# Routing tokens to experts row tile by row tile, with four expert blocks known from the first six row tiles

## The chip, the core and the metric

The kernel runs on one core of a Trainium2 chip. The core has TensorE (PE, matrix products; its weight loads are listed apart as PEld), VectorE (DVE), ScalarE (ACT), GpSimd (POOL) and SyncE (SP), which issues transfers. Each runs its own list of instructions in order, and they meet at semaphores. The metric is the device time in microseconds of one execution, as the median of several.

## The reference

`x` is 1354 rows of 256, `adj` a 1354 x 1354 matrix. The block is one attention layer and one mixture of experts, both with a residual:

```python
x = x + attention(layernorm(x), bias 2 * adj)            # 1354 x 1354 scores, softmax, times v
xf = layernorm(x)
logits = xf @ router_w                                   # 8 experts
gate_vals, idx = jax.lax.top_k(logits, 2)
gates = jax.nn.softmax(gate_vals, axis=-1)
for e in range(8):
    h = jax.nn.relu(xf @ w1[e] + b1[e]) @ w2[e] + b2[e]  # 256 -> 1024 -> 256
    y = _layernorm(xf + h, gamma[e], beta[e])
    out = out + w[:, None] * y                           # w: the gate where idx is e, else 0
x = x + out
```

## The kernel before, in words

The rows are cut into `T` = 11 row tiles of 128 (the last has 74 rows). Attention goes over them one by one. For row tile t PE turns the exponentials (`turn_probs`, L522), makes the scores of tile t + 1 (`scores`, L512), and weighs the values (`weigh_high`, `weigh_low`, L530). ACT and DVE work one tile ahead and behind: DVE's `add_attention` (L801 to L821) finishes a tile (new x, logits, the two best experts, variance), POOL takes the inverse root (`rsqrt`, L1255), DVE's `norm_x` (L827) writes the normalised row tile, and SP stores it to `xf_rows` in DRAM. DVE's `take_scores` (L774 to L781) and ACT's `exponentials` (L1104) prepare the next `turn_probs`.

Then the tokens are sorted by expert, so that only the two chosen experts work on a token. The 2708 pairs of token and expert are laid out in `SLOT_TILES` = 29 expert tiles of 128 slots, each of one expert, padded where a block isn't full. Before, this is done once, after the last row tile (L874 to L933). DVE compares and sums, PE counts (`before` and `ones` times the membership matrix, L576 to L582), DVE makes one-hot rows in four steps (L918 to L924), and PE multiplies them (L590), which puts token and gate of every slot into PSUM. POOL and DVE turn that into tables: `slot_token`, `slot_row`, `slot_gate`, `tile_expert_i`.

An expert tile i then takes these steps. POOL gathers its 128 token rows from `xf_rows` (`gather`, L1286), PE turns them (`turn_x`, L606), ACT copies them (`take_xT`, L1160), PE multiplies with w1 (`layer1`, L617, 32 products), ACT adds the bias and applies relu (`take_h`, L1169) and makes the high part (`split_h`, L1176), DVE makes the low part (L986), and PE multiplies with w2 in high and low parts (`layer2`, L626, 24 products). ACT and DVE split the w2 of the expert (L1155, L977). DVE normalises (L944 to L965), with POOL's inverse root, and POOL adds the rows to `out` in DRAM with an accumulating indirect transfer (`add_rows`, L1305). One such add waits until the one before it has landed:

```python
pool.wait_ge(sum_added, 16 * i)
pool.wait_ge(index_ready, i + 1)
pool.wait_ge(y_ready, i + 1)
```

POOL's step i is `rsqrt(i - 2)`, `add_bias(i + 1)` (L1293, after `turn_x(i + 1)`), `gather(i + 3)`, `add_rows(i - 2)`. The order on every engine is the order in which its code is written. There is no scheduler.

## Time and profile before

| | us |
|---|---|
| median of 3 runs | 379.63 (379.53 to 381.08) |
| the profiled execution, its own time | 378.04 |
| its span, first to last instruction | 376.2 |
| PE busy in the span | 342.3 (91%) |
| DVE, ACT, POOL busy | 281.9, 223.1, 193.7 |

The page gives each engine's busy share, also in 40 slices of the span, and PEclk, the clock that TensorE was granted, in tenths of full speed. A timeline row has the start, the time taken, the engine, the line, what is written and read, and in brackets how long the engine stood idle before it and what ended that. "issue" there is time in which the profile shows nothing that the engine waited for. The median of the runs is 1.6 us above the profiled execution, whose own time is 1.8 us above its span.

### The profile page before, as it was taken

To read this page: it belongs to the slowest core of one execution; us is meant where nothing else is said; L and a number is where in the kernel's file an instruction comes from. 1 tells how busy PE (TensorE), PEld (TensorE's weight loads), DVE (VectorE), ACT (ScalarE), POOL (GpSimd) and SP (SyncE) were. 2 spreads that over 40 slices of the span, in tenths; PEclk is the share of its full clock that TensorE was granted. 3 is DMA by queue.
4 is the path that set the end of the run, shared out by engine and by line. 5 is a ranking of instruction groups with operands and counts; after the bars stand their busy time and mean duration, and the time that the engine had idled before them with its cause. 6 is when DMAs were issued, how large, how long until landed. Compare 5 with 4: busy or idle time off the path is not lost. (4 is left out here: it accounts for less than half of the span.)

```text
span 376.2 us, 9199 instructions
## 1 busy us (share of the span) xinstructions
PE 342.3 (91%) x2594; PEld 322.1 (86%) x2594; DVE 281.9 (75%) x821; ACT 223.1 (59%) x519; POOL 193.7 (51%) x278
## 2 busy tenths in 40 slices
PE   8999999999999845999999999999999999999930
PEld 4778899999999734799999999999999999999930
DVE  4655467777777669259989889889889889889870
ACT  4665544444444302088878887887887887887800
POOL 1192000000100001557988887887887877886842
PEclk9999999999999995599999999999999999999985
DMA  8999943333332105146677666666666676676212
GB/s 252 339 348 354 406 133 104 102 102 102 115 102 70 43 30 219 34 141 224 172 183 231 149 220 190 149 221 182 153 229 182 149 224 178 153 230 166 30 15 28
DMA packets 29567, 62.58 MB, mean 166 GB/s; under 512 B 2464, under 2 KB 19710, under 8 KB 29424
## 3 DMA queue, kind: packets, MB, share of 16 engines
q1 hardware_dynamic: 22912, 53.74, 43.5%
q0 software_dynamic: 5568, 7.61, 11.1%
q10 hardware_dynamic: 1072, 1.05, 0.9%
q8 instruction: 6, 0.10, 0.1%
q14 instruction: 9, 0.07, 0.1%
HBM read 55.69 MB, written 6.71 MB: 166 GB/s over the span
## 5 line engine op out<-in xcount | busy, mean ns | idle before, releaser
L617 PE MATMUL psum<-xT_slot,w_now 128*128 128x128 f32 x928 | 111.6, 279 | 2.9 <-ACT xT_slot L1160 1.7
L617 PEld LDWEIGHTS psum<-xT_slot,w_now 128*128 128x128 f32 x928 | 107.2, 194 | 8.1 <-issue 4.8
L1255 POOL TENSOR_TENSOR rstd<-var,minus_half 128x1 f32<-128x1 f32 x40 | 55.6, 1390 | 94.9 <-DVE var L821 93.3
L1169 ACT ACTIVATE hT_sb<-psum,b_tiles 128x128 f32<-128x128 f32 x232 | 65.8, 366 | 30.2 <-PE psum L617 16.8
L1293 POOL TENSOR_TENSOR xb_slot<-x_slot,norm_sb 128x256 f32 (+1 forms) x29 | 47.7, 1645 | 5.9 <-PE psum L606 5.8
L1305 POOL DMA_INDIRECT out<-y_out,row_now x29 | 47.8, 1650 | 5.5 <-issue 5.5
L1286 POOL DMA_INDIRECT x_slot<-xf_rows,token_now x27 | 36.1, 1338 | 7.7 <-DVE y_out L965 7.3
L977 DVE TENSOR_TENSOR w_lo_even<-w_sb,w_hi_even 128x1024 fp32r<-128x1024 f32 x30 | 37.1, 1238 | 0.5 <-issue 0.5
L626 PE MATMUL psum<-w_hi_even,h_hi_even 128*128 128x256 f32 x120 | 35.1, 293 | 2.0 <-DVE h_lo_even L986 2.0
L1155 ACT ACTIVATE w_hi_even<-w_sb 128x2048 fp32r x15 | 28.7, 1912 | 11.7 <-POOL tile_expert_i L1275 5.1
L961 DVE SCALAR_TENSOR_TENSOR y_mid<-y_mid,rstd,norm_sb 128x256 f32<-128x256 f32 x29 | 21.7, 748 | 18.0 <-POOL rstd L1255 18.0
L977 DVE TENSOR_TENSOR w_lo_odd<-w_sb,w_hi_odd 128x1024 fp32r<-128x1024 f32 x28 | 34.1, 1219 | 1.3 <-ACT w_hi_odd L1155 1.3
L626 PE MATMUL psum<-w_lo_even,h_hi_even 128*128 128x256 f32 x120 | 33.9, 282 | 0.0
L626 PE MATMUL psum<-w_hi_even,h_lo_even 128*128 128x256 f32 x120 | 33.9, 282 | 0.0
L626 PE MATMUL psum<-w_hi_odd,h_hi_odd 128*128 128x256 f32 x112 | 32.8, 293 | 0.0
L626 PE MATMUL psum<-w_lo_odd,h_hi_odd 128*128 128x256 f32 x112 | 31.6, 282 | 0.0
L626 PE MATMUL psum<-w_hi_odd,h_lo_odd 128*128 128x256 f32 x112 | 31.6, 282 | 0.0
L1104 ACT ACTIVATE prob<-adj_sb,neg_max 128x512 f32<-128x512 f32 (+1 forms) x33 | 21.8, 663 | 14.9 <-DVE neg_max L781 14.9
L1155 ACT ACTIVATE w_hi_odd<-w_sb 128x2048 fp32r x14 | 26.8, 1913 | 5.7 <-PE psum L626 3.4
L1112 ACT ACTIVATE pT_hi<-psum 128x512 fp32r<-128x512 f32 (+2 forms) x44 | 16.7, 465 | 16.5 <-PE psum L522 16.5
L1210 POOL TENSOR_TENSOR held_pool<-minus_half 128x1 f32<-128x1 f32 x56 | 13.9, 248 | 22.4 <-DMA out<-y_out,row_now 15.7
L512 PE MATMUL psum<-k_hi,q_hi 128*128 128x512 f32 (+1 forms) x66 | 25.1, 381 | 0.0
(185 smaller groups left out, 811.2 us busy)
## 6 DMA issues: line engine op xcount, KB each, us to landing
w_now<-w SPq DMA_DIRECT2D x29, 1024.0 KB, 5.2
w_sb<-w SPq DMA_DIRECT2D x8, 1024.0 KB, 12.0
adj_sb<-adj SPq DMA_DIRECT2D x10, 677.0 KB, 4.3
norm_sb<-norm_rows SPq DMA_DIRECT2D x1, 3072.0 KB, 16.8
out<-x_res SPq DMA_DIRECT2D x11, 128.0 KB
xf_rows<-xf_now SPq DMA_DIRECT2D x10, 128.0 KB
x_res<-x SPq DMA_DIRECT2D x3, 256.0 KB, 5.1
wqk_sb<-wqk ACTq DMA_DIRECT2D x1, 516.0 KB, 4.0
```

Source lines behind the costliest of these rows:

```text
L512: m = pe.matmul(psum[:, b, 0:kn], q[:, c, :], k[:, c, k0:k0 + kn], start=(c == 0 and j == 0), stop=(c == DC - 1 and j == 2))
L617: m = pe.matmul(psum[:, 2 * u + b, f * P:(f + 1) * P], w1_now[:, u, c, at:at + P], xT_slot[:, c, :], start=(c == 0), stop=(c == DC - 1))
L626: m = pe.matmul(psum[:, 4 + 2 * u, 0:D], h[u][:, c, :], w[u][:, c, :], start=(c == 0 and j == 0), stop=(c == FC - 1 and j == 2))
L961: dve.scalar_tensor_tensor(y_mid[:], y_mid[:], rstd2[:, 0:1], row(norm_sb[:, bass.ds(e, 1), 2, :]), ALU.mult, ALU.add).then_inc(y_step, 1)
L977: m = dve.tensor_tensor(w2_lo[u][:, cs, :].rearrange("p c d -> p (c d)"), w2_sb[:, bass.ds(e, 1), cs, :].rearrange("p e c d -> p (e c d)") ...
L1104: act.activation(prob[:, k0:k0 + kn], adj_sb[:, u, k0:k0 + kn], ACT.Exp, bias=neg_max[:, 0:1], scale=-1.0, accum_out=part_sum[:, b:b + 1]) ...
L1155: act.activation(w2_hi[u][:], w2_sb[:, bass.ds(e, 1)].rearrange("p e c d -> p (e c) d"), ACT.Copy)\
L1169: m = act.activation(hT_sb[:, c * P:(c + 1) * P], psum[:, 2 * u + b, f * P:(f + 1) * P], ACT.Relu, bias=bias[:, c:c + 1])
L1255: pool.tensor_tensor(rstd2[:], var2[:], minus_half[:, 0:1], ALU.pow).then_inc(done, 1)
L1286: pool.indirect_dma_start(x_slot[:, u], None, xf_dram, bass.IndirectOffsetOnAxis(ap=tokens, axis=0))\
L1293: pool.tensor_tensor(xb_slot[:, bass.ds(i % XB_RING, 1), :], x_slot[:, u:u + 1], norm_sb[:, bass.ds(e, 1), 0, :], ALU.add).then_inc(xb_rea ...
L1305: pool.indirect_dma_start(out, bass.IndirectOffsetOnAxis(ap=row_now[u][:, 0:1], axis=0), y_out[:, u], None, compute_op=ALU.add).then_inc(s ...
```

## The change

Routing moves into the attention loop, one row tile behind it. For each row tile POOL finds the members (`find_members`, 4 operations), PE ranks them with three small products (`rank_tile`, bfloat16, 8 columns), ACT copies the ranks from PSUM (`take_rank`), POOL works out the slot of each of the two pairs of a token (`find_slots`, 5 operations), ACT and DVE make the gates (`exp_gap`, `find_gates`), and POOL writes 8 bytes (token number and gate) per pair into a slot table in DRAM (`store_slots`, 2 indirect transfers). Each expert has room for 11 blocks of 128 slots in that table, and SP fills the table at the start. The one-hot products, their DVE work and the bias product are gone; b1 is loaded turned by the host and indexed by the expert.

After six row tiles at least four blocks of 128 slots are full. `list_units(0)` on DVE finds which, POOL reads them from the table (`read_table`), PE turns the part (`turn_table`) and DVE copies it (`take_slots`). These four are the first expert tiles, and they gather from a second copy of the first six row tiles, `xf_early`. The other 25 are listed by `list_units(1)` after the last row tile. The number of expert tiles stays 29. Buffers of the expert stage now lie over others: `w1_now` over the queries and keys, so that the first w1 transfers wait for the last scores and not for the end of attention.

The loops over the row tiles on SP, DVE, ACT and POOL are written out; PE's runs over tiles 2 to 5 and is written out behind. So are the first expert tiles (PE's loop starts at tile 6 and not 2).

The order on PE at the end of attention, before. The first row is the last product of the last row tile; `member`, `blk_hot`, `row_hot` and `b_rows` belong to routing, and L606 and L617 are the first expert tile.

```order
L530 MATMUL psum<-v_hi,pT_lo 128x264 x11
L576 MATMUL psum<-member,before 128x88
...
L582 MATMUL psum<-member,ones 128x8 x11
L590 MATMUL psum<-blk_hot,row_hot 128x90 x22
L598 MATMUL psum<-expert_hot,b_rows 128x29 x8
L606 MATMUL psum<-ident,x_slot 128x128 x2
L415 MATMUL psum<-ident 128x512
L617 MATMUL psum<-xT_slot,w_now 128x128 x16
```

The same place in the changed kernel. L640 and L651 turn the rows of expert tiles 0 and 1, L662 is `layer1`, and L593 to L600 rank the last row tile.

```order
L640 MATMUL psum<-ident,x_slot 128x128 x2
L561 MATMUL psum<-v_hi,pT_lo 128x264 x11
L651 MATMUL psum<-ident,x_slot 128x128 x2
L662 MATMUL psum<-xT_slot,w_now 128x128 x16
L593 MATMUL psum<-member,before 128x8
L596 MATMUL psum<-members,ones 128x8
L597 MATMUL psum<-expert_base,ones 128x8
L600 MATMUL psum<-members,ones 128x8
L662 MATMUL psum<-xT_slot,w_now 128x128 x16
```

Nothing of routing stands any more between the last attention product and the first `layer1`; the last rank stands between the first `layer1` and the second.

POOL in the changed kernel, from the end of attention to the second early gather. In the kernel before, POOL has only the L1255 row once per row tile here. L1335 to L1346 are `find_slots` of row tile 9, L1354 its two scatters, L1376 and L1378 `add_bias(0)`, L1368 to L1371 `gather(2)`, and L1323 and L1326 `find_members` of row tile 10.

```order
L1335 TENSOR_TENSOR slot_pick<-hot,rank 128x16
...
L1346 CAST slot_i<-slot_pick 128x2
L1354 DMA slots<-ent,slot_i 13568x2 x2
L1376 TENSOR_LOAD tile_expert_i
L1376 ISA x2
L1378 ISA
L1378 TENSOR_TENSOR xb_slot<-x_slot,norm_sb 128x256
L1368 COPY token_now_144<-slot_row 128x1
L1267 TENSOR_TENSOR held_pool<-minus_half 128x1
L1371 DMA x_slot<-xf_early,token_now_144 128x256
L1323 TENSOR_SCALAR hot<-expert_no,best_at 128x8 x2
L1326 TENSOR_TENSOR member<-hot 74x8
```

The member row of the last row tile, for which PE's L593 above waits, is behind two scatters, a bias and a gather.

DVE at the end of attention, before and then changed. L801 and L803 begin `add_attention` of the last row tile, L827 and L829 are `norm_x` of the one before it, and L977 (then L1008) splits w2.

```order
L794 RECIPROCAL row_inv<-row_sum 128x1
L827 TENSOR_SCALAR xf_now<-x_res,moments_92,rstd_94 128x256
L829 TENSOR_SCALAR best<-top,rstd_94 128x2
L801 SCALAR_TENSOR_TENSOR logit<-psum,row_inv,x_logit 128x8
L803 SCALAR_TENSOR_TENSOR x_res<-psum,row_inv,x_res 128x256
```

```order
L900 TENSOR_TENSOR ent<-gate_e,ent 128x1
L973 TENSOR_LOAD tile_expert_i
L973 ISA x2
L1008 ISA
L1008 TENSOR_TENSOR w_lo_even<-w_sb,w_hi_even 128x1024
L1008 ISA
L1008 TENSOR_TENSOR w_lo_even<-w_sb,w_hi_even 128x1024
L861 SCALAR_TENSOR_TENSOR logit<-psum,row_inv,x_logit 128x8
L863 SCALAR_TENSOR_TENSOR x_res<-psum,row_inv,x_res 128x256
```

The last `add_attention` now stands behind both halves of the first w2 split.

The diff, cut to its core:

```diff
+    EARLY = 4
+    EARLY_TILES = 6
+    UNITS = [(0, EARLY), (EARLY, SLOT_TILES)]
...
+    xf_early = nc.dram_tensor("xf_early", (EARLY_TILES * P, D), F32, kind="Internal").ap()
+    slots = nc.dram_tensor("slots", (BLOCKS * P, 2), F32, kind="Internal").ap()
...
             sp.wait_ge(experts_ready, 1)
-            sp.wait_ge(pv_done, T)
+            sp.wait_ge(q_ready, T)
+            sp.wait_ge(s_done, SB * T)
             load_w1(0, 0)
             load_w1(1, 1)
...
+            def rank_tile(t, first=False, count=False):
+
+                pe.wait_ge(member_ready, t + 1)
+                pe.matmul(psum[:, 7, 0:E], before[:], row(member[:, bass.ds(t, 1), :]), start=True, stop=False)
+                if not first:
+                    pe.wait_ge(members_ready, t)
+                pe.matmul(psum[:, 7, 0:E], ones[:], row(members[:, bass.ds(t, 1), :]), start=False, stop=False)
+                m = pe.matmul(psum[:, 7, 0:E], ones[0:1, :], expert_base[:], start=False, stop=True)
+                if count:
+                    pe.wait_ge(members_ready, t + 1)
+                    m = pe.matmul(psum[:, 7, E:2 * E], ones[:], members[:, t + 1, :], start=True, stop=True)
+                m.then_inc(rank_done, 1)
...
+            def turn_table(stage):
+
+                a, b = UNITS[stage]
+                pe.wait_ge(table_read[stage], 16)
+                for c in range(2):
+                    at = BANK // 4 * (1 + c)
+                    m = pe.transpose(psum[:, 7, at:at + b - a], tab[stage][0:b - a, :, c], ident[0:b - a, 0:b - a])
+                m.then_inc(table_turned, 1)
...
+                pe.wait_ge(rank_taken, t - 1)
+                rank_tile(t - 1)
                 weigh_low(t)
...
+            for t in range(EARLY_TILES, T):
+                turn_probs(t)
+                if t + 1 < T:
+                    scores(t + 1)
+                pe.wait_ge(x1_ready, t)
+                if t == EARLY_TILES + 2:
+                    pe.wait_ge(rank_taken, t - 1)
+                    turn_table(0)
+                weigh_high(t)
+                if t != EARLY_TILES + 2:
+                    pe.wait_ge(rank_taken, t - 1)
+                    rank_tile(t - 1, count=(t == EARLY_TILES))
+                if t == T - 1:
+                    pe.wait_ge(x_gathered[0], 16)
+                    for c in range(DC):
+                        m = pe.transpose(psum[:, 0, c * P:(c + 1) * P], x_slot[:, 0, c * P:(c + 1) * P], ident[:])
+                    m.then_inc(xT_done, 1)
+                weigh_low(t)
+                if t == EARLY_TILES + 2:
+                    pe.wait_ge(slots_ready, 1)
+                    rank_tile(t - 1)
...
-            pe.wait_ge(slots_ready, 2)
-            turn_x(0, 0)
-            keep_busy(1)
+            turn_x(1, 1)
             layer1(0, 0)
-            turn_x(1, 1)
-            pe.wait_ge(b1_ready, 1)
+            pe.wait_ge(rank_taken, T - 1)
+            rank_tile(T - 1, count=True)
             layer1(1, 1)
             turn_x(2, 0)
             layer2(0, 0)
-            with pe.Fori(2, SLOT_TILES - 2, 2) as i:
+            layer1(2, 0)
+            turn_x(3, 1)
+            pe.wait_ge(x1_ready, T)
+            layer2(1, 1)
+            pe.wait_ge(rank_taken, T)
+            turn_table(1)
+            layer1(3, 1)
+            layer2(2, 0)
+            turn_x(4, 0)
+            layer2(3, 1)
+            layer1(4, 0)
+            turn_x(5, 1)
+            layer1(5, 1)
+            turn_x(6, 0)
+            layer2(4, 0)
+            with pe.Fori(6, SLOT_TILES - 2, 2) as i:
...
+                if t > 0:
+                    dve.wait_ge(xf_stored, 16 * (t + 1))
+                    dve.wait_ge(xf_early_stored, 16 * min(t, EARLY_TILES))
                 dve.wait_ge(rstd2_ready, t + 1)
...
+            def find_gates(t):
+
...
+            def list_units(stage):
...
+                dve.wait_ge(rank_taken, tiles)
...
+                link(dve.tensor_tensor(tile_cmp[:], rank[:, tiles - 1, E:2 * E].unsqueeze(2).broadcast_to((P, E, T)),
+                                       edges[:, stage:stage + 1, :].broadcast_to((P, E, T)), ALU.is_gt))
+                link(dve.tensor_reduce(tiles_of[:], tile_cmp[:], AX.X, ALU.add))
...
+                dve.tensor_scalar(col_i[:, stage:stage + 1], col_f[:], part[:, 0:1], None, ALU.add).then_inc(columns_ready, 1)
...
+                link(dve.tensor_tensor(expert_cmp[:, 0:units], tile_no[:, 0:units].unsqueeze(2).broadcast_to(shape),
...
+                dve.tensor_scalar(tile_expert_i[:, a:b], expert_f[:, 0:units], -1.0, None, ALU.add).then_inc(experts_ready, 1)
+                if not stage:
+                    link(dve.tensor_scalar(used[:], block_start[:], -1.0, float(EARLY), ALU.mult, ALU.add))
+                    link(dve.scalar_tensor_tensor(used[:], used[:], 0.0, tiles_of[:], ALU.max, ALU.min))
+                    link(dve.tensor_tensor(expert_blocks[:, 1, :], expert_blocks[:, 0, :], used[:], ALU.add))
...
+            for t in range(1, T):
+                add_attention(t - 1)
+                take_probs(t)
+                norm_x(t - 1)
+                if t + 1 < T:
+                    take_scores(t + 1, (t + 1) % 2)
+                if t + 2 < T:
+                    take_q(t + 2)
+                if t < T - 1:
+                    find_gates(t - 1)
+                if t == EARLY_TILES:
+                    list_units(0)
+                if t == EARLY_TILES + 2:
+                    take_slots(0)
...
-            step(0, 0, finish=False)
+            dve.wait_ge(s_done, SB * T)
+            find_gates(T - 2)
+            e = expert_of(0)
+            split_w2(0, 0, e, 0)
+            split_w2(0, 0, e, 1)
+            add_attention(T - 1)
+            norm_x(T - 1)
+            split_h(0, 0, 0)
+            find_gates(T - 1)
+            split_h(0, 0, 1)
+            list_units(1)
+            dve.wait_ge(pv_done, T)
             step(1, 1, finish=False)
             step(2, 0, first=True)
+            take_slots(1)
             step(3, 1, first=True)
...
+            for t in range(1, T - 1):
+                take_probs(t)
+                if t + 2 < T:
+                    act.wait_ge(s_done, SB * (t + 2))
+                    take_q(t + 2)
+                exp_gap(t - 1)
+                act.wait_ge(inv_ready, t + 1)
+                exponentials(t + 1, (t + 1) % 2)
+                take_rank(t - 1)
...
+                if first and i == 0:
+                    exp_gap(T - 1)
+                    take_rank(T - 1)
...
+            def find_members(t):
...
+                pool.wait_ge(best_ready, t + 1)
+                for k in range(K):
+                    m = pool.tensor_scalar(hot[:, t, k, :], expert_no[:], best_at[:, t, k:k + 1], None, ALU.is_equal)
+                m.then_inc(hot_ready, 1)
+                pool.wait_ge(hot_ready, t + 1)
+                pool.tensor_tensor(member[0:rows, t, :], hot[0:rows, t, 0, :], hot[0:rows, t, 1, :], ALU.add)\
...
+            def find_slots(t):
+
+                pool.wait_ge(rank_taken, t + 1)
+                pool.tensor_tensor(slot_pick[:], hot[:, t], rank[:, t, 0:E].unsqueeze(1).broadcast_to((P, K, E)), ALU.mult)\
+                    .then_inc(slot_step, 1)
...
+                    pool.tensor_tensor(slot_pick[:, :, 0:n], slot_pick[:, :, 0:n], slot_pick[:, :, n:2 * n], ALU.add)\
...
+                pool.tensor_copy(slot_i[:, t, :], slot_pick[:, :, 0]).then_inc(slot_step, 1)
...
+            def store_slots(t):
+
+                rows = TAIL if t == T - 1 else P
+                pool.wait_ge(slot_step, 5 * t + 5)
+                pool.wait_ge(gate_ready, t + 1)
+                for k in range(K):
+                    pool.indirect_dma_start(slots, bass.IndirectOffsetOnAxis(ap=slot_i[0:rows, t, k:k + 1], axis=0),
+                                            ent[0:rows, t, k, :], None).then_inc(slot_stored, 16)
...
+            def read_table(stage, tiles):
...
+                pool.wait_ge(columns_ready, stage + 1)
+                pool.wait_ge(slot_stored, 16 * K * tiles)
+                pool.indirect_dma_start(tab[stage][0:b - a].rearrange("u p c -> u (p c)"), None,
+                                        slots.rearrange("(b p) c -> b (p c)", p=P),
+                                        bass.IndirectOffsetOnAxis(ap=col_i[0:b - a, stage:stage + 1], axis=0))\
+                    .then_inc(table_read[stage], 16)
...
+            pool.wait_ge(table_ready, 16)
...
+            for t in range(T - 1):
+                find_members(t)
+                rsqrt(t, moments2_ready, rstd2_ready)
+                if t == EARLY_TILES + 2:
+                    pool.wait_ge(slots_ready, 1)
+                    pool.wait_ge(xf_early_stored, 16 * EARLY_TILES)
+                    gather(0, 0, xf_early)
+                    gather(1, 1, xf_early)
+                if t > 0:
+                    find_slots(t - 1)
+                    if t > EARLY_TILES:
+                        pool.wait_ge(table_read[0], 16)
+                    store_slots(t - 1)
+                if t == EARLY_TILES:
+                    read_table(0, EARLY_TILES)
+            find_slots(T - 2)
+            store_slots(T - 2)
+            pool.wait_ge(norm_loaded, 16)
+            add_bias(0, 0)
+            gather(2, 0, xf_early)
+            find_members(T - 1)
+            rsqrt(T - 1, moments2_ready, rstd2_ready)
+            find_slots(T - 1)
+            store_slots(T - 1)
+            add_bias(1, 1)
+            gather(3, 1, xf_early)
+            read_table(1, T)
+            add_bias(2, 0)
             pool.wait_ge(x1_stored, 16 * (T + 1))
+            rsqrt(0, y_moments, y_rstd)
+            add_rows(0, 0, True)
+            pool.wait_ge(xf_stored, 16 * (T + 1))
             pool.wait_ge(slots_ready, 2)
-            step(2, 0, first=True)
+            gather(4, 0, xf_dram)
+            add_bias(3, 1)
+            gather(5, 1, xf_dram)
             step(3, 1)
```

## Rows read from the trace of the kernel before

**Rows 1.** The page: busy us, share of the span, instructions of each engine.

```profile
PE 342.3 (91%) x2594; PEld 322.1 (86%) x2594; DVE 281.9 (75%) x821; ACT 223.1 (59%) x519; POOL 193.7 (51%) x278
```

**Rows 2.** Stretch, length, then PE, PEld, DVE, ACT, POOL busy; clock, DMA share, GB/s.

```profile
140.00:145.00 5.00, 0.05 (x1) 0.05 (x1) 4.69 (x16) 1.59 (x1) 1.82 (x5) 0.50 0.04 11
```

**Rows 3.** Timeline of attention, row tiles 8 to 10: start, us taken, engine, line.

```profile
109.91 1.37 PE L522 MATMUL psum<-ident,prob 128*128 128x128 f32 x11
...
111.73 0.55 POOL L1255 TENSOR_TENSOR rstd<-var,minus_half 128x1 f32<-128x1 f32 x1 [8.18 <-DVE var L821]
...
113.75 0.39 DVE L827 TENSOR_SCALAR xf_now<-x_res,moments,rstd 128x256 f32<-128x256 f32 x1
...
117.26 0.71 ACT L1104 ACTIVATE prob<-adj_sb,neg_max 128x512 f32<-128x512 f32 x1
...
118.85 1.37 PE L522 MATMUL psum<-ident,prob 128*128 128x128 f32 x11
119.05 0.23 DVE L801 SCALAR_TENSOR_TENSOR logit<-psum,row_inv,x_logit 128x8 f32<-128x8 f32 x1 [2.27 <-PE psum L530]
...
120.33 0.17 DVE L818 TENSOR_SCALAR best_at<-top_at 128x2 f32<-128x2 uint32 x1
...
124.84 0.69 DVE L774 CUSTOM_DVE_ANT_0 adj_sb<-psum,adj_sb 128x512 f32<-128x512 f32 x1 [1.63 <-issue]
```

**Rows 4.** Timeline of the last attention product and of routing.

```profile
133.41 1.50 PE L530 MATMUL psum<-v_hi,pT_lo 128*128 128x264 f32 x11
...
137.44 0.42 PE L582 MATMUL psum<-member,ones 128*128 128x8 bf16 x11
...
139.39 0.24 DVE L894 TENSOR_TENSOR tile_cmp<-psum,tile_edges 128x88 f32<-128x88 f32 x1
...
140.46 0.40 DVE L898 TENSOR_TENSOR expert_cmp<-tile_no,block_start 128x232 f32<-128x232 f32 x1
```

**Rows 5.** Timeline of the first expert tiles.

```profile
152.38 1.26 POOL L1286 DMA_INDIRECT x_slot<-xf_rows,slot_token  x1 [9.38 <-DVE slot_gate L933]
153.94 0.96 POOL L1286 DMA_INDIRECT x_slot<-xf_rows,slot_token  x1 [0.30 <-issue]
...
155.56 0.66 PE L606 MATMUL psum<-ident,x_slot 128*128 128x128 f32 x2 [0.86 <-DMA x_slot<-xf_rows,slot_token]
...
156.43 1.23 POOL L1293 TENSOR_TENSOR xb_slot<-x_slot,norm_sb 128x256 f32<-128x256 f32 x1 [1.53 <-PE psum L606]
...
157.73 0.19 POOL L1283 COPY token_now<-slot_token 128x1 int32<-128x1 int32 x1
158.00 0.19 POOL L1210 TENSOR_TENSOR held_pool<-minus_half 128x1 f32<-128x1 f32 x1
...
160.87 1.14 ACT L1169 ACTIVATE hT_sb<-psum,b_tiles 128x128 f32<-128x128 f32 x4 [4.16 <-PE psum L617]
...
163.32 1.75 DVE L977 TENSOR_TENSOR w_lo_even<-w_sb,w_hi_even 128x1024 fp32r<-128x1024 f32 x1
164.05 1.06 POOL L1283 COPY token_now<-slot_token 128x1 int32<-128x1 int32 x1
...
164.91 1.92 ACT L1155 ACTIVATE w_hi_odd<-w_sb 128x2048 fp32r x1
164.99 0.68 DVE L986 TENSOR_TENSOR h_lo_even<-hT_sb,h_hi_even 128x512 fp32r<-128x512 f32 x1
```

**Rows 6.** Timeline of the expert stage: turn and layer1 on PE, adds on POOL.

```profile
186.92 0.38 PE L606 MATMUL psum<-ident,x_slot 128*128 128x128 f32 x2
...
190.01 3.74 PE L617 MATMUL psum<-xT_slot,w_now 128*128 128x128 f32 x32
...
192.69 1.63 POOL L1305 DMA_INDIRECT out<-y_out,row_now  x1 [0.23 <-issue]
...
347.61 1.64 POOL L1305 DMA_INDIRECT out<-y_out,row_now  x1 [0.17 <-issue]
...
352.88 2.37 POOL L1305 DMA_INDIRECT out<-y_out,row_now  x1 [0.21 <-issue]
```

468 lines of the change are left out of this document (202 added, 266 removed).

## The prediction

> **What bounds the kernel now.** I read the page first, then busy time by stretch, then the timelines of attention, of the seam and of the expert stage. On the page PE is busy 91% of the span [rows 1], so at most some 34 us are idle, and the question is where they lie. The stretches show it: from 140 to 145 us PE works 0.05 of 5 us while DVE works 4.69, and the clock stands at 0.50, the lower level of 1.2 GHz [rows 2]. That is routing. The last attention product ends at 133.41 + 1.50 = 134.9 [rows 4], and the first operation of an expert tile, its turn, starts at 155.56 [rows 5]. So the seam is worth some 20 us, and the change is aimed at it.
>
> Two more limits matter. In attention PE is full: one row tile every 118.85 - 109.91 = 8.94 us, and DVE has 2.27 us of idle time before the next tile [rows 3]. In the expert stage the adds to `out` come at 192.69 (that of tile 2, counted from 0) and at 347.61 (that of tile 24), 7.04 us apart [rows 6]. They wait for each other, so whatever the seam gives back shows as an earlier add of tile 2. I therefore compute that one number: when tile 2 is added. From there on I take 7.04 us per tile and the same tail, since the expert loop is the same work.
>
> **A. Attention gets longer.** Nine ranks of three products: eleven such products take 0.42 us [rows 4], so a rank is 0.11, with its waits I take 0.15, 1.3 in all (bounds 1.0 and 2.7). `find_gates` and POOL's work per tile are hidden: DVE has 2.27 idle, and POOL has stood idle 8.18 before its one operation [rows 3]. Behind `find_members` (0.9) the inverse root moves from 112.3 to some 113.2, `norm_x` asks for it at 113.75. `list_units(0)` is not hidden. It has 13 linked operations, 0.27 each by (140.46 - 139.39) / 4 [rows 4], with the rest 3.7 us. It waits for the rank that ACT copies only behind the exponentials, so it begins where the next tile's work would (119.05), and all of it delays the next `take_scores`. The exponentials are some 1.6 ahead of PE (117.26 against 118.85 [rows 3]), so PE waits 2.2. The end of DVE's loop goes, with the 1.63 of nothing at 124.84 [rows 3]; most of it was hidden, I take 0.4 back (0 to 1.6). Sum 1.3 + 2.2 - 0.4 = 3.1: attention ends at 138.0.
>
> **B. The first layer.** ACT copies the rank of tile 9, splits w2 (1.92) and copies two turned tiles (0.4 each), so the first `layer1` runs 139.9 to 143.7 at full clock (3.74 for its 32 products at 190.01 [rows 6]). Its w1 left when the last scores were done and is long there.
>
> **C. PE waits for the last rank.** The member row of row tile 10 is behind POOL's queue. Prices by [rows 5]: a small operation with its handover 0.27 (157.73 to 158.00), hence `find_members` 0.9 and `find_slots` 1.5; an indirect transfer 1.56 until the next may start and 0.96 for the second, so `store_slots` 2.5; a gather with its copies 1.8; a bias 1.2. The trace has no transfer of 8-byte rows. From both sides: 1.9 a pair (2 x 0.96) and 4.7 (2 x 2.37, the costliest add of [rows 6]); I take 2.5, as these are plain transfers of 128 rows too. POOL starts with row tile 8 at 120.50 + 3.2 = 123.7 [rows 3]. Tile 8: 0.9 + 0.6 (root) + 2 x 1.8 (early gathers) + 1.5 + 2.5 = 9.1, more than a row tile has, 132.8. Tile 9: 5.5, 138.3. Then slots and stores of tile 9 at 4.0, 0.8 more for a w2 split of DVE beside them, 143.1; bias 1.2, gather 1.8, members 0.9: 147.0. PE has been free since 143.7, so it stands 3.5, and the second `layer1` ends at 151.0.
>
> **D. The ladder on DVE.** Root 0.6, `norm_x` and gap 0.6, ACT's exponential and rank 0.5: 148.7. ACT's relu 1.14 and split 0.63, DVE's low part 0.7: 151.2. `list_units(1)` 11 x 0.27 + 0.3 = 3.3: 154.5, where `step(1)` starts; 0.6 + 2 x 1.2 + 2 x 0.7 = 4.4: 158.9. `step(2)` with moments, finish and `take_slots`: 0.6 + 1.8 + 1.2 + 1.1 + 0.7 + 1.2 + 0.7 + 0.4 = 7.7: 166.6. Only then may POOL gather tile 4. Its rows are turned 0.5 + 3.2 + 0.3 later (152.38 to 155.56 [rows 5]) at 170.6. The table itself is read by 160, so it isn't late. POOL does bias 3 and gather 5 meanwhile, root 1 at 172.2, and DVE, which waits for it inside `step(3)`, finishes row, low parts and split 3.7 later, 175.9. PE stands again, some 5 us, until `layer2(3)`, 2.8 (between the turn's end at 187.3 and 190.01 lies one [rows 6]), then `layer1(4)`, 3.8, and the turn of tile 5, 0.4: 182.9. From a turn to its add it takes 192.69 + 0.3 - 187.3 = 5.7, of which POOL's own backlog was 0.6 [rows 6]: 5.1, so 188.0. The sums take each operation with its end, though the next starts about 0.06 before, some 20 times on this path: 186.8.
>
> **Sum.** 192.7 - 186.8 = 5.9 us earlier. Against the profiled execution's own 378.0 that is 372.1, and the median of the runs stands 1.6 above it: 373.7. With the cheap scatter, rank and loop end it is 370, with the dear ones (three pairs at 2.2 more) and a clock that falls during the two stands 378.
>
> **A rule that speaks against it.** POOL's copy took 1.06 us at 164.05 beside DVE's w2 split of 1.75, and 0.19 at 157.73 without it [rows 5]. The Trainium skill ("SBUF — State Buffer", section "Who interferes with whom") says that the two share ports under an exclusive lock, and a DVE operation with two SBUF inputs and a POOL operation that reads SBUF block each other wholly. This row agrees. By that rule each of POOL's new small operations in the seam would wait out a split, where my sum has one such wait.
>
> **Rivals.**
> 1. The stands vanish. POOL's queue is short enough for the last rank, and the root of tile 1 is there when DVE asks. For it: POOL is idle in 49% of the span [rows 1]. Against it: the queue above, longer than a row tile at tile 8. Price: 3.5 less, and half of the 5: 367.7. Chance 0.2.
> 2. POOL and DVE block each other in the seam (the rows at 163.32 and 164.05 in [rows 5]). Six more waits of 0.87 (1.06 - 0.19) on the path, since some 18 of POOL's operations lie beside splits and low parts: 373.7 + 5.2 = 378.9. Chance 0.14.
> 3. The change doesn't do what it says: the early tiles run in the seam, but the second table comes so late that PE waits behind tile 3 for what it won. From the chain in D: about 6 us more between last member row and `take_slots`. 380. Chance 0.07.
> 4. Slower: POOL becomes the bound of attention. Per row tile it has 0.9 + 0.6 + 1.5 = 3.0 and a pair of scatters. It decides once a pair costs over 5.9, since a tile has 8.94; at 6.5 it eats the gain. At 7.3 a pair, ten tiles stretch by 1.4 each: 373.7 + 14 = 388. For it: an 8-byte row has no price in this trace. Against it: no issue on POOL here costs over 2.37 [rows 6]. Chance 0.08.
>
> **How the numbers follow.** Forecast 0.48, with its own range of 370 to 378; the rivals above; 0.03 for what I name nowhere. The measurement of this kernel tells 0.5%, 1.9 us, from no change. Faster than that (under 377.7) are nearly all of the forecast, rival 1 and under half of rival 2: 0.73. Within it, the rest of rivals 2 and 3: 0.13. Slower 0.14. The range for 8 in 10 goes from 367.5, which leaves out part of rival 1, to 380, which leaves out rival 4 and little more.
>
> **What would show it.** In the changed trace, attention's last product should end at 138 (136 to 140), with one row tile near 11 us after `list_units(0)`. L1354 on POOL should come in pairs of 2.5 us. The first `layer1` should start near 140, and PE should stand 3 to 4 us at the rank between the first two, released by POOL. It should stand again before `layer2` of tile 3, released by DVE. The clock should stay at 1.00 from 130 to 170 but for a dip. The add of tile 2 should be issued near 187, and the adds after it 7.04 apart. The prediction is wrong if the adds come in another rhythm, if the row tiles before `list_units(0)` are longer than 9.2, or if the early tiles are complete before 170 and the gain is above 10.

## The result and the profile after

The changed kernel takes 385.1 us (median of 4 runs, 382.0 to 386.2) against 379.9 for the kernel before on the same chip (4 runs, 379.5 to 381.1). The ratio is 1.0139, with a 95% interval of 1.0101 to 1.0177. Ratios here and below leave out an execution more than 1.5% above the fastest of its kernel. I had forecast 373.7 with a range of 367.5 to 380: the kernel became slower where I said faster, and the time lies outside the range. The profiled execution took 386.2 with a span of 384.4; before it was 378.0 and 376.2.

The number I had worked out was the time at which tile 2 is added to `out`. It is read on POOL, in the timeline of the changed kernel (start, us taken, engine, line, operation, and in brackets the idle time before it and who ended it). The same rows show what POOL does with the slot table:

```profile
112.98 1.10 POOL L1354 DMA_INDIRECT slots<-ent,slot_i  x1 [0.53 <-POOL slot_i L1346]
114.38 0.96 POOL L1354 DMA_INDIRECT slots<-ent,slot_i  x1 [0.30 <-issue]
119.69 0.95 POOL L1362 DMA_INDIRECT tab<-slots,col_i  x1 [4.34 <-DMA slots<-ent,slot_i]
...
121.80 0.57 POOL L1316 TENSOR_TENSOR rstd<-var,minus_half 128x1 f32<-128x1 f32 x1
...
160.61 1.35 POOL L1354 DMA_INDIRECT slots<-ent,slot_i  x1 [0.30 <-issue]
...
168.60 1.72 POOL L1362 DMA_INDIRECT tab<-slots,col_i  x1 [3.37 <-DMA slots<-ent,slot_i]
...
171.18 0.58 POOL L1316 TENSOR_TENSOR rstd<-var,minus_half 128x1 f32<-128x1 f32 x1
...
199.56 1.62 POOL L1390 DMA_INDIRECT out<-y_out,row_now  x1 [0.53 <-issue]
...
346.84 1.61 POOL L1390 DMA_INDIRECT out<-y_out,row_now  x1 [0.23 <-issue]
```

The add of tile 2 comes at 199.56, not at 186.8, and 6.9 us later than before [rows 6]. Behind it the rhythm is the old one: (346.84 - 199.56) / 21 = 7.01 us per tile. So what made the kernel slower lies ahead of 199.56, as the prediction assumed, and I follow PE through it:

```profile
105.20 1.37 PE L553 MATMUL psum<-ident,prob 128*128 128x128 f32 x11
...
114.85 1.81 PE L553 MATMUL psum<-ident,prob 128*128 128x128 f32 x11 [0.18 <-ACT prob L1148]
...
122.10 0.37 PE L609 MATMUL psum<-ident,tab 4*128 4x4 f32 x2 [1.74 <-DMA tab<-slots,col_i]
...
126.79 1.42 PE L553 MATMUL psum<-ident,prob 128*128 128x128 f32 x11
...
137.82 2.17 PE L553 MATMUL psum<-ident,prob 128*128 128x128 f32 x11 [1.52 <-ACT prob L1148]
140.76 1.22 PE L561 MATMUL psum<-v_hi,pT_hi 128*128 128x264 f32 x4 [0.78 <-ACT pT_hi L1156]
...
146.18 1.57 PE L561 MATMUL psum<-v_hi,pT_lo 128*128 128x264 f32 x11
...
149.32 3.84 PE L662 MATMUL psum<-xT_slot,w_now 128*128 128x128 f32 x32 [1.35 <-ACT xT_slot L1211]
154.86 0.17 PE L593 MATMUL psum<-member,before 128*128 128x8 bf16 x1 [1.70 <-POOL member L1326]
...
155.15 5.44 PE L662 MATMUL psum<-xT_slot,w_now 128*128 128x128 f32 x32
...
173.49 0.39 PE L609 MATMUL psum<-ident,tab 25*128 25x25 f32 x2 [2.23 <-DMA tab<-slots,col_i]
...
185.25 0.55 PE L671 MATMUL psum<-w_hi_odd,h_hi_odd 128*128 128x256 f32 x1 [4.53 <-DVE h_lo_odd L1017]
...
193.90 0.38 PE L651 MATMUL psum<-ident,x_slot 128*128 128x128 f32 x2
```

The last attention product ends at 146.18 + 1.57 = 147.8; before it was 134.9 [rows 4], and the forecast was 138.0. Taking the differences of the turns' starts (L553 here, L522 before) from both traces, the 12.8 us come from: a start of attention 1.9 later (40.34 against 38.42); six row tiles that are 0.38 longer each, 2.3; the row tile that starts at 105.20, 0.7; the one from 114.85 to 126.79, 3.0; the one from 126.79 to 137.82, 1.8; and the last one, 3.1, most of it at the low clock. About 1 us of the later start is not shown to be the change's. Over all profiles, attention starts at 39.6 to 40.3 where the clock falls to 0.50 near 13 us; that happened in this execution and also, at 39.6, in one of the kernel before with a load split. Where the clock does not fall there, the variants of the changed kernel start it at 38.9 to 39.3 (39.8 with more filling products at the start).

Between 137 and 200 PE then stands eight times. The stretches (length, busy us of PE, PEld, DVE, ACT, POOL, granted clock, DMA share, GB/s) show what that does to the clock, which before had one long valley [rows 2] and now has three:

```profile
130.00:140.00 10.00, 8.42 (x58) 7.11 (x56) 5.36 (x34) 2.33 (x8) 6.89 (x18) 0.94 0.70 259
140.00:150.00 10.00, 7.89 (x46) 7.54 (x47) 3.66 (x11) 4.35 (x9) 6.26 (x15) 0.71 0.11 36
150.00:160.00 10.00, 8.30 (x62) 8.10 (x61) 6.12 (x27) 5.49 (x13) 7.40 (x16) 0.83 0.23 50
160.00:170.00 10.00, 9.24 (x81) 9.05 (x80) 8.82 (x20) 8.78 (x24) 5.99 (x7) 1.00 0.73 217
170.00:180.00 10.00, 7.77 (x67) 7.56 (x66) 6.06 (x14) 5.19 (x11) 7.65 (x13) 1.00 0.48 132
180.00:190.00 10.00, 5.47 (x29) 5.27 (x28) 7.00 (x14) 2.81 (x3) 7.62 (x10) 0.66 0.44 137
```

The second `layer1` shows what the low clock costs: 5.44 us at 155.15 for the 32 products that take 3.84 at 149.32. What held PE is read on DVE and on the queue of SP (no idle times stand there):

```profile
104.66 0.25 DVE L917 TENSOR_TENSOR tile_cmp<-rank,edges 128x88 f32<-128x88 f32 x1 [1.48 <-ACT rank L1168]
...
122.51 0.41 DVE L888 TENSOR_SCALAR xf_now<-x_res,moments,rstd 128x256 f32<-128x256 f32 x1 [3.30 <-POOL rstd L1316]
...
134.61 0.69 DVE L834 CUSTOM_DVE_ANT_0 adj_sb<-psum,adj_sb 128x512 f32<-128x512 f32 x1 [3.42 <-issue]
...
151.43 0.22 DVE L861 SCALAR_TENSOR_TENSOR logit<-psum,row_inv,x_logit 128x8 f32<-128x8 f32 x1
...
172.32 0.48 DVE L996 SCALAR_TENSOR_TENSOR y_mid<-y_mid,rstd,norm_sb 128x256 f32<-128x256 f32 x1 [2.82 <-POOL rstd L1316]
...
181.60 0.78 DVE L996 SCALAR_TENSOR_TENSOR y_mid<-y_mid,rstd,norm_sb 128x256 f32<-128x256 f32 x1 [3.08 <-POOL rstd L1316]
```

```profile
111.98 0.43 SPq L409 DMA_DIRECT2D adj_sb<-adj  x1
...
123.31 0.29 SPq L409 DMA_DIRECT2D adj_sb<-adj  x1
```

I read the chain from 112.98 on. POOL issues the two scatters of row tile 5 until 115.34. Next in its queue is the read of the first table, which waits until the scatters have landed: it stands 4.34 us, until 119.69. Behind it in the same queue are the members and the root of row tile 7, so the root comes at 121.80. DVE stands 3.30 for it. SP stores what DVE makes and only then issues the last adjacency load, at 123.31. DVE's scores for the last row tile start at 134.61, after 3.42 of idle time that the profile calls issue, since it shows no releaser. ACT's exponentials follow, PE stands 1.52 and 0.78, and the clock is at 0.50 from 139 to 145, while the last products run. PE itself has stood 1.74 for the table at 122.10, in front of a full row tile. The chain is read from the order of the queues and from these rows; which of its links are worth anything the experiments tell.

### The profile page after: what moved, and what is told of

Its sections match the earlier page's. It is cut to its first block and busy times, and to the rows that moved or that the text cites. A ratio compares the mean times of both kernels' runs of the same rounds, so it can differ in the third digit from the quotient of the medians.

```text
span 384.4 us, 9158 instructions
## 1 busy us (share of the span) xinstructions
PE 342.8 (89%) x2571; PEld 320.5 (83%) x2571; DVE 278.1 (72%) x848; ACT 224.9 (58%) x540; POOL 238.6 (62%) x405
## 5 line engine op out<-in xcount | busy, mean ns | idle before, releaser
L662 PE MATMUL psum<-xT_slot,w_now 128*128 128x128 f32 x928 | 112.5, 280 | 6.0 <-ACT xT_slot L1211 5.1
L662 PEld LDWEIGHTS psum<-xT_slot,w_now 128*128 128x128 f32 x928 | 107.5, 194 | 10.7 <-ACT xT_slot L1211 6.7
L1220 ACT ACTIVATE hT_sb<-psum,b1T 128x128 f32<-128x128 f32 x232 | 65.7, 366 | 46.5 <-PE psum L662 30.3
L1316 POOL TENSOR_TENSOR rstd<-var,minus_half 128x1 f32<-128x1 f32 x40 | 53.8, 1345 | 0.5 <-DVE var L987 0.4
L1390 POOL DMA_INDIRECT out<-y_out,row_now x29 | 48.6, 1675 | 6.7 <-issue 6.7
L1378 POOL TENSOR_TENSOR xb_slot<-x_slot,norm_sb 128x256 f32 (+1 forms) x29 | 41.8, 1441 | 6.4 <-PE psum L651 6.3
L1008 DVE TENSOR_TENSOR w_lo_even<-w_sb,w_hi_even 128x1024 fp32r<-128x1024 f32 x30 | 37.0, 1237 | 5.3 <-ACT w_hi_even L1206 5.3
L996 DVE SCALAR_TENSOR_TENSOR y_mid<-y_mid,rstd,norm_sb 128x256 f32<-128x256 f32 x29 | 20.9, 721 | 24.1 <-POOL rstd L1316 24.1
L1371 POOL DMA_INDIRECT x_slot<-xf_rows,token_now x25 | 32.8, 1313 | 7.9 <-DVE y_out L1000 7.4
L1008 DVE TENSOR_TENSOR w_lo_odd<-w_sb,w_hi_odd 128x1024 fp32r<-128x1024 f32 x28 | 34.2, 1221 | 0.3 <-issue 0.3
L1323 POOL TENSOR_SCALAR hot<-expert_no,best_at 128x8 f32<-128x8 f32 x22 | 6.6, 311 | 40.3 <-DVE best_at L878 40.2
L1354 POOL DMA_INDIRECT slots<-ent,slot_i x22 | 24.7, 1122 | 10.2 <-issue 5.7
```

What stands on the lines that cost most here:

```text
L662: m = pe.matmul(psum[:, 2 * u + b, f * P:(f + 1) * P], w1_now[:, u, c, at:at + P], xT_slot[:, u, c, :], start=(c == 0), stop=(c == DC - 1))
L1008: m = dve.tensor_tensor(w2_lo[u][:, cs, :].rearrange("p c d -> p (c d)"), w2_sb[:, bass.ds(e, 1), cs, :].rearrange("p e c d -> p (e c d)") ...
L1220: m = act.activation(hT_sb[:, c * P:(c + 1) * P], psum[:, 2 * u + b, f * P:(f + 1) * P], ACT.Relu, bias=bias[:, c:c + 1])
L1316: pool.tensor_tensor(rstd2[:], var2[:], minus_half[:, 0:1], ALU.pow).then_inc(done, 1)
L1354: pool.indirect_dma_start(slots, bass.IndirectOffsetOnAxis(ap=slot_i[0:rows, t, k:k + 1], axis=0), ent[0:rows, t, k, :], None).then_inc(sl ...
L1371: pool.indirect_dma_start(x_slot[:, u], None, table, bass.IndirectOffsetOnAxis(ap=token_now[u][:, 0:1], axis=0))\
```

## The experiments

All kernels were timed beside the kernel before, whose median was 378.4 to 379.9 in these jobs. Times of variants are medians; single runs of the changed kernel and its variants scatter by 2 us to each side, those of the kernel before by 1, and the mean clock of a run varies with them (0.956 to 0.973 over the four of the changed kernel). So I read 1 us or less as nothing. The changed kernel was timed in the job with 379.9, the variants in jobs with 378.4 to 379.8; against 385.1, a difference of medians therefore shows about 1 us too much, and the ratios are the fairer measure. The changed kernel has 1.0139.

**Four edits, each alone.** The first theory was that of the chain above: waits that hang on each other, with the first table's trip as the root.

First, POOL reads the table behind the root:

```diff
                 rsqrt(t, moments2_ready, rstd2_ready)
+                if t == EARLY_TILES + 1:
+                    read_table(0, EARLY_TILES)
...
-                if t == EARLY_TILES:
-                    read_table(0, EARLY_TILES)
```

> The changed kernel with POOL's read of the first table moved behind find_members and the root of row tile 7. In the changed kernel POOL stands 4.34 us before this read (119.69), the root of tile 7 comes 122.4, DVE stands 3.30 for it, the store and with it the last adjacency load leave at 123.31, DVE stands 3.42 and PE 1.52 + 0.78, and the clock is at 0.50 from 139 to 145. Theory of the chain: all of this goes, attention ends 4 to 5 us earlier and the kernel takes 380 to 381. Rival, the next wait takes over: PE already stands 1.74 for the table and the seam waits for POOL anyway, so less than 1 us is won: 384 to 385.

Measured: 387.1 (383.3 to 389.1), ratio 1.0225 (1.0175 to 1.0275). No gain, and perhaps a loss. In its profile the load did leave earlier (118.50), and attention ended at 142.9. But PE still stood 1.47 for the table, the clock fell behind that stand (0.55 from 122 to 124), and the row tile took 13.2 us for 11.9. That execution was the fastest of the four; what the other three met isn't recorded. The run with all edits, below, shows one way in which it can be worse.

Second, the last adjacency load in two:

```diff
-                sp.dma_start(adj_sb[0:rows, ...], adj[...])
+                sp.dma_start(adj_sb[0:64, ...], adj[t * P:t * P + 64, :])
+                sp.dma_start(adj_sb[64:rows, ...], adj[t * P + 64:..., :])
```

> The changed kernel with the last row tile's adjacency rows loaded by two transfers, of 64 and of 10 rows, in place of one of 74. The one of 74 takes 9.2 us from issue to landing at 54 GB/s and a DMA share of 0.13, the others of 128 rows 4.5. Theory: the shape of the transfer decides, DVE's stand of 3.42 before the last scores goes though the load still leaves at 123.31, PE's 1.52 + 0.78 and the low clock go too, 381. Rival: the wait is an issue wait of DVE with another cause (the load has long landed), and nothing changes: 385.

Measured: 381.6 (380.5 to 385.0), ratio 1.0078 (1.0049 to 1.0107). 3.5 us won by the medians, 2.3 by the ratios. The load left almost as late, at 122.26, but DVE's last scores begin without idle time:

```profile
129.94 0.68 DVE L838 CUSTOM_DVE_ANT_0 adj_sb<-psum,adj_sb 128x512 f32<-128x512 f32 x1
```

In the changed kernel this transfer of 74 rows runs at a DMA share of 0.12 to 0.16 once the other transfers are through, and DVE's scores begin 11.3 us after its issue (123.31 to 134.61). Its packets run from 124.29 to 134.08, 1.9 at a time; in this run those of the two transfers run from 123.61 to 125.74, 12.5 at a time. The 9.2 us of the expectation belong to the first two loads of 128 rows, issued at 6.6 and 7.1 us. The share is the column ahead of the last:

```profile
129.00:130.00 1.00, 1.00 (x6) 0.82 (x5) 1.00 (x2) 0.75 (x3) 0.92 (x4) 1.00 0.20 59
130.00:131.00 1.00, 1.00 (x7) 0.81 (x6) 1.00 (x6) 0.00 (x0) 0.76 (x3) 1.00 0.12 43
131.00:132.00 1.00, 1.00 (x10) 1.00 (x9) 0.20 (x2) 0.20 (x1) 0.90 (x3) 1.00 0.16 58
```

A share of 0.12 is two of sixteen engines. The Trainium skill ("DMA: Bandwidth & Descriptors", section "Why a DMA increments its semaphore by 16 and not by 1") says that such a transfer uses the largest number of engines up to 16 that divides its slowest dimension: 2 for 74 rows, 16 for 64, 10 for 10. The share of the last transfer and the packets of both kernels agree with it.

Attention ended at 141.9, 5.8 earlier, but in this profile the add of tile 2 came only 3.1 earlier, at 196.44. The rest stood here, in the run's PE timeline, where it had been 1.70:

```profile
152.29 0.17 PE L597 MATMUL psum<-member,before 128*128 128x8 bf16 x1 [5.00 <-POOL member L1330]
```

Third, the last row tile first: DVE adds its attention ahead of the w2 split, POOL finds its members ahead of bias 0 and gather 2.

```diff
+            add_attention(T - 1)
             split_w2(0, 0, e, 0)
             split_w2(0, 0, e, 1)
-            add_attention(T - 1)
             norm_x(T - 1)
...
             store_slots(T - 2)
+            find_members(T - 1)
+            rsqrt(T - 1, moments2_ready, rstd2_ready)
             pool.wait_ge(norm_loaded, 16)
             add_bias(0, 0)
             gather(2, 0, xf_early)
-            find_members(T - 1)
-            rsqrt(T - 1, moments2_ready, rstd2_ready)
```

> The changed kernel with two orders changed in the seam: DVE adds the attention of row tile 10 ahead of the first w2 split (it starts at 151.43, though its product is done at 147.8), and POOL finds its members ahead of bias 0 and gather 2. Theory of the chain: PE's stand of 1.70 before the last rank goes, and the clock's fall to 0.50 from 155 to 159 with it, about 3 us: 382. Rival: POOL and DVE are held by the later stands (2.23 for the second table, 4.53 for the low part of h), which give the same time whatever happens before: 385.

Measured: 383.8 (380.9 to 385.0), ratio 1.0111 (1.0078 to 1.0144), 1.3 won, on the edge of what can be told and between theory and rival. The stand for the rank went, and one of 1.99 for the gather of tile 2 took its place.

Fourth, the roots of expert tiles 0 and 1 go ahead of what waits in POOL's queue:

```diff
             gather(3, 1, xf_early)
-            read_table(1, T)
             add_bias(2, 0)
-            pool.wait_ge(x1_stored, 16 * (T + 1))
             rsqrt(0, y_moments, y_rstd)
+            read_table(1, T)
+            pool.wait_ge(x1_stored, 16 * (T + 1))
...
             gather(4, 0, xf_dram)
+            rsqrt(1, y_moments, y_rstd)
             add_bias(3, 1)
```

> The changed kernel with POOL's roots of expert tiles 0 and 1 moved ahead: root 0 and bias 2 ahead of the second table's read, root 1 ahead of bias 3 and gather 5. DVE stands 2.82 for root 0 and 3.08 for root 1, PE 4.53 behind the second, and the clock is at 0.50 from 185 to 190. Theory of the chain: DVE starts the low parts of tiles 2 and 3 two to three us earlier, PE's 4.53 falls to 1 or 2 and the clock's fall goes: 4 to 5 us won, 380 to 381. Rival: the second table's landing (PE stands 2.23 for it) and take_slots set the time of tile 4, and only 1 us is won: 384.

Measured: 382.2 (380.1 to 385.9), ratio 1.0065 (1.003 to 1.01), 2.9 won, again between theory and rival. PE's 4.53 fell to 1.81; its stand for the second table was 3.19 here.

**All four, and the place of the first turn.**

> The changed kernel with all four edits of the runs before: first table's read behind the root of row tile 7, the last adjacency load in two transfers, the last row tile ahead of the w2 split and of bias 0, roots 0 and 1 ahead. Alone they gave medians of 387.1, 381.6, 383.8 and 382.2 against 385.1. Theory of the chain (each removed wait uncovers the next, and together the uncovered ones go too): in the run with the adjacency edit PE's wait for the last rank grew from 1.70 to 5.00 us, which the third edit takes away, so together they give more than their sum of 3.5 + 1.3 + 2.9: about 376, under the kernel before. Rival (the second table sets the time of tile 4 whatever comes before): 380.

Measured: 382.3 (379.2 to 385.0), ratio 1.0079 (1.0041 to 1.0116), the same ratio as with the load alone. The rival was nearer, for a reason that neither theory had. In this run's PE timeline the first table came like this:

```profile
123.16 0.37 PE L613 MATMUL psum<-ident,tab 4*128 4x4 f32 x2 [3.97 <-DMA tab<-slots,col_i]
```

POOL had issued the read at 118.65, earlier than in the changed kernel, and the table was there 4.5 us later, against 2.4 there. In front of a row tile's high products PE takes that spread in full. POOL too has to wait, since it may not scatter again before the read has landed. So I moved only the turn:

```diff
-                    turn_table(0)
                 weigh_high(t)
+                if t == EARLY_TILES + 2:
+                    turn_table(0)
```

> As the run before, and PE turns the first table behind the high products of row tile 8, 3 us later. Theory of the chain: PE's stand of 1.1 to 1.7 us for the table goes, and with it the chance that the clock falls there; 1.5 us less than the run before. Rival: what PE wins in attention it loses at the last rank or at the second table, same time as the run before.

Measured: 378.0 (376.2 to 381.8), ratio 1.0004 (0.997 to 1.0038): 4.2 won by one moved line by the medians, 2.8 by the ratios, about as much as by the four edits together. PE's row in this run has no idle time (in the two runs of the seam below whose table took 4.3 and 4.5 us, 1.2 us of the stand were left at this place too):

```profile
121.53 0.40 PE L613 MATMUL psum<-ident,tab 4*128 4x4 f32 x2
```

Then ACT's first split went behind its two copies:

```diff
-            split_w2(0, 0, expert_of(0))
             take_xT(0, bank=0)
             take_xT(1)
+            split_w2(0, 0, expert_of(0))
```

> As the run before, and ACT copies the two first turned tiles ahead of its first w2 split (1.91 us). Theory: PE's stand of 1.35 before the first layer goes, 1 us less. Rival: it only lengthens the stand at the last rank, no change.

Measured: 377.1 (375.0 to 379.3), ratio 0.9967 (0.9939 to 0.9995). PE's 1.33 before the first `layer1` went, 0.9 us won, which can't be told from nothing.

**Does the turn do it alone, and the attention edits without the seam's?**

> The changed kernel with one edit: PE turns the first table behind the high products of row tile 8 in place of ahead of them, 3.1 us later. With the four other edits this edit gave 378.0 for 382.3. Theory of the table's round trip: PE stands for scatter, read and landing in front of a full row tile (1.74 us in the profile of the changed kernel, 3.97 in that of the four edits), and what follows, DVE's late scores and the fall of the clock, hangs on it; alone the edit wins 3 to 4 us, 381 to 382. Rival: alone it wins nothing, since the last adjacency load still leaves late at 123.3 and PE stands for that one (1.52 + 0.78): 384 to 385.

Measured: 384.8 (383.4 to 385.3, three executions; a fourth took 849), ratio 1.0164 (1.013 to 1.0198): nothing, as the rival said. PE did not stand for the table, but then stood 1.44 at the next rank until DVE had taken the turned table, and 1.86 at the last row tile for the late load.

> The changed kernel with two edits: the last adjacency load in two transfers, and the first table turned behind the high products of row tile 8. Alone they gave 381.6 and 385.1, against 385.1. Theory: each hides a wait of the same row tiles (the late load, and the stand for the table with its spread of landings from 2.4 to 4.5 us), together 380. Rival: what the turn wins was seen only in the kernel where POOL's read stands behind the root, and here the two give no more than the load alone, 381.6.

Measured: 382.8 (380.3 to 383.8), ratio 1.0083 (1.0047 to 1.0118): no more than the load alone, as the rival said.

> The changed kernel with the three edits of attention alone: the first table's read behind the root of row tile 7, its turn on PE behind the high products of tile 8, the last adjacency load in two transfers. Attention then ends near 140 as in the kernel with all edits, for 147.8. Theory: the seam gives back most of it, since PE's wait for the last rank grew from 1.70 to 5.00 where the load alone was mended: 380 to 381.5. Rival: the seam just follows, 378, and the seam's own edits were worth nothing.

Measured: 381.3 (381.1 to 382.3), ratio 1.0076 (1.0047 to 1.0106). The load alone had given 1.0078, so the two edits of the table add nothing that can be told here. Attention ended at 140.3 in this run, 7.4 us earlier than in the changed kernel, and the add of tile 2 came 5.0 earlier:

```profile
150.68 0.17 PE L597 MATMUL psum<-member,before 128*128 128x8 bf16 x1 [5.00 <-POOL member L1331]
...
194.60 1.62 POOL L1395 DMA_INDIRECT out<-y_out,row_now  x1 [0.53 <-issue]
```

So a third of what is mended in attention is given back in the seam at once, and the kernel is still slower than the one before, with an attention that ends 2.3 behind my forecast. The seam's own edits are worth another 4 us (381.3 to 377.1, 1.0076 to 0.9967).

**Controls.** The kernel before, with the load in two:

> The kernel before, with only its last adjacency load in two transfers of 64 and 10 rows. There DVE stands 1.63 us before the last scores and PE 0.78. Theory that the load's shape decides in both kernels: attention ends up to 1 us earlier and the kernel takes 378 to 379, 0 to 1 less. Rival: attention is bound by PE there and nothing moves.

Measured: 378.8 (377.6 to 380.6), ratio 1.0008 (0.9984 to 1.0032): nothing. From the first turn to the last product attention was 0.7 shorter in its profile (95.8 for 96.5), and none of that arrived. There the load leaves early enough, at 114.73 in the kernel before. The slow transfer is old; the change made it late.

The start of the program:

```diff
-            keep_busy(2)
+            keep_busy(3)
...
-            dve.memset(member[64:P, T - 1, :], 0.0)
...
             dve.tensor_scalar(ident[:], ...).then_inc(consts, 1)
+            dve.memset(member[64:P, T - 1, :], 0.0)
```

> The fastest kernel so far (all edits, 377.1) with three in place of two filling products at the start and the memset of the member rows behind the identity. In six of eight profiles of the changed kernel and its variants PE stands 0.2 to 0.6 us before the first turn and 0.2 to 0.75 for the router, in most of them the clock is at 0.50 around 13 us, and attention starts 0.5 to 1.9 us later than before. Theory: the stands start the fall, filling them keeps the clock, attention starts at 38.9 and 0.5 to 1 us is won. Rival: the extra product delays the first turn by what it saves, no change.

Measured: 377.7 (376.5 to 380.5), ratio 0.9977 (0.9948 to 1.0005), and attention still began at 39.8. The clock did not fall at the start, but the filling products delay the first turn from 5.40 to 6.96, and nothing is won. What makes the clock fall near 13 us in some executions and not in others I have not settled.

**The seam: what is its bound?**

First the last row tile to the front on POOL, on DVE and, not shown, on ACT, whose copy of the rank goes ahead of its split of h:

```diff
+            find_members(T - 1)
+            rsqrt(T - 1, moments2_ready, rstd2_ready)
             find_slots(T - 2)
             store_slots(T - 2)
-            find_members(T - 1)
-            rsqrt(T - 1, moments2_ready, rstd2_ready)
...
+            norm_x(T - 1)
             split_w2(0, 0, e, 0)
             split_w2(0, 0, e, 1)
-            norm_x(T - 1)
```

> The fastest kernel so far (all edits, 377.1) with the last row tile first in the seam: POOL finds its members and root ahead of slots and scatters of row tile 9, DVE makes its normed rows ahead of the w2 split, ACT copies its rank ahead of its split of h. Theory of the chain (the second table's round trip, from the last member row to PE's turn at 168.07, sets tile 4): member row 3.5 us earlier at 143.9, last scatters some 2 us earlier, PE's stand of 2.64 for the rank gone, 1 to 2 us won, 375 to 376. Rival: the table read waits for POOL's own queue of gathers, nothing is won, 377.

Measured: 380.8 (376.3 to 385.0), ratio 1.0002 (0.9969 to 1.0035), no better than the kernel it started from (377.1, 0.9967); by the ratios it is 1.3 us worse, and the intervals overlap. The rank's stand went and this came in its place:

```profile
155.92 0.69 PE L656 MATMUL psum<-ident,x_slot 128*128 128x128 f32 x2 [6.71 <-DMA x_slot<-xf_early,token_now]
```

Gather 2 now stood behind the slots and scatters of row tile 9 in POOL's queue, and in the stretch from 150 to 160 the clock was 0.56.

Then PE's second turn later:

```diff
-            turn_table(1)
             layer1(3, 1)
             layer2(2, 0)
+            turn_table(1)
             turn_x(4, 0)
```

> As the run before, and PE turns the second table behind layer1 of tile 3 and layer2 of tile 2 in place of ahead of them. Theory: PE fills its stand of 1.62 for the table with 6.5 us of products, but take_slots and with it the gather of tile 4 come later by up to 5; PE then stands at the turn of tile 4, so 0 to 1 us won against the run before. Rival: the later turn costs what it saves, 1 us lost.

Measured: 384.0 (382.5 to 384.8), ratio 1.0122 (1.009 to 1.0155), worse by 3 to 4.5 more: PE stood 4.05 at the turn of tile 4 and 3.82 before `layer2` of tile 3.

Then more cover, with the calls of the seam written out for six tiles. Not shown: the last row tile stays ahead as in the run with 380.8, POOL gathers tiles 0 and 1 ahead of the members of row tile 9, and tiles 2 and 3 ahead of the scatters of row tiles 9 and 10:

```diff
-    EARLY = 4
-    EARLY_TILES = 6
+    EARLY = 6
+    EARLY_TILES = 7
...
             turn_x(5, 1)
+            turn_table(1)
             layer2(3, 1)
             layer1(5, 1)
```

> Six full blocks, known from seven row tiles, in place of four from six, on top of the edits of the fastest kernel so far (377.1). Two more early tiles give PE some 13 us of products (2 x 6.66) while the second table makes its trip; POOL gathers tiles 2 and 3 ahead of the scatters of row tiles 9 and 10, tile 4 behind them. Theory (a), the second table's trip of some 27 us behind attention's end is the bound of the seam: PE's stands of 1.62 for the table and those behind it (1.81, 1.38) go, layer1 runs without a gap from 141, the add of tile 2 comes near 185, 7 earlier: 371 to 373. Theory (b), POOL's queue and the clock are the bound: PE stands for gathers in place of for the table, 376 to 378.

Measured: 377.9 (376.7 to 383.3), ratio 0.996 (0.9942 to 0.9979). Theory (a), that the second table's trip is the bound, falls: PE doesn't stand for that table any more, yet nothing is won over the best kernel with four tiles. Cover and order changed together here, so this run doesn't price the cover by itself. PE stands for gathers at the turns of tiles 2, 4 and 5, and DVE for roots, all out of POOL's queue:

```profile
152.25 0.69 PE L656 MATMUL psum<-ident,x_slot 128*128 128x128 f32 x2 [4.15 <-DMA x_slot<-xf_early,token_now]
...
169.06 0.44 PE L656 MATMUL psum<-ident,x_slot 128*128 128x128 f32 x2 [1.11 <-DMA x_slot<-xf_early,token_now]
...
177.81 0.60 PE L656 MATMUL psum<-ident,x_slot 128*128 128x128 f32 x2 [1.86 <-DMA x_slot<-xf_early,token_now]
```

```profile
173.21 0.78 DVE L1001 SCALAR_TENSOR_TENSOR y_mid<-y_mid,rstd,norm_sb 128x256 f32<-128x256 f32 x1 [3.09 <-POOL rstd L1325]
...
192.94 0.75 DVE L1001 SCALAR_TENSOR_TENSOR y_mid<-y_mid,rstd,norm_sb 128x256 f32<-128x256 f32 x1 [4.99 <-POOL rstd L1325]
```

Two rows of POOL and one of DVE from the same run show why gather 2 was late. A holding operation that takes 0.19 elsewhere took 1.14, and a gather that takes 1.0 took 1.89, both beside DVE's w2 split of 2.35 us:

```profile
144.79 2.35 DVE L1013 TENSOR_TENSOR w_lo_even<-w_sb,w_hi_even 128x1024 fp32r<-128x1024 f32 x2
...
144.92 1.14 POOL L1276 TENSOR_TENSOR held_pool<-minus_half 128x1 f32<-128x1 f32 x1
146.22 1.89 POOL L1380 DMA_INDIRECT x_slot<-xf_early,token_now  x1 [0.16 <-issue]
```

The Trainium skill ("SBUF — State Buffer", section "Who interferes with whom") says that the two engines exclude each other on a shared port pair. The first row agrees; the gather is longer by 0.89 and lies beside the split for 0.92. It is 1.8 us at one place ((1.14 - 0.19) + (1.89 - 1.00)); I made no run that takes it away by itself.

The last run changes the order of POOL's queue in the kernel with six early tiles. With it PE ranks the last row tile behind `layer1` of tile 1 and turns the table ahead of `layer1` of tile 4, ACT copies the last rank behind its first step, and DVE takes the slots one tile earlier:

```diff
+            add_bias(0, 0)
+            gather(2, 0, xf_early)
             find_members(T - 1)
             rsqrt(T - 1, moments2_ready, rstd2_ready)
-            add_bias(0, 0)
-            gather(2, 0, xf_early)
...
+            add_rows(0, 0, True)
             read_table(1, T)
-            add_rows(0, 0, True)
...
+            gather(6, 0, xf_dram)
             add_rows(1, 1)
             rsqrt(2, y_moments, y_rstd)
-            gather(6, 0, xf_dram)
```

> The kernel with six early tiles, with POOL's queue in another order: gather 2 ahead of the last row tile's members, the add of tile 0 ahead of the second table's read, gather 6 ahead of the add of tile 1; PE ranks the last row tile behind layer1 of tile 1 and turns the table ahead of layer1 of tile 4, DVE takes the slots ahead of step 4. Theory: POOL's order is the bound, PE's 4.15 before the turn of tile 2 goes and with it the fall of the clock to 0.66 from 150 to 160, DVE's 4.99 for root 2 goes: 3 to 5 us less than six early tiles gave, 373 to 375. Rival: POOL's sum of work is the bound (it has no gap of over 0.3 us from 129 to 166), any order gives the same, 377 to 378.

Measured: 373.5 (372.1 to 374.6), ratio 0.9847 (0.982 to 0.9873). This is the kernel that beats both: 5.2 us under the kernel before in the same job, and some 4 under the same work in another order. So POOL's sum of work is not what bounds the run with 377.9; the order is, though PE, ACT and DVE changed theirs along with POOL. The same order with four early tiles wasn't run, so whether the two more tiles are needed for it stays open. Its add of tile 2:

```profile
187.94 1.87 POOL L1399 DMA_INDIRECT out<-y_out,row_now  x1 [0.15 <-issue]
```

The add of tile 2 comes 4.8 us earlier than before [rows 6], close to what I had forecast for the change itself. The busy times from 140 to 200 us, first of this kernel, then of the changed one:

```profile
140.00:200.00 60.00, 52.59 (x423) 51.44 (x424) 44.09 (x103) 41.16 (x88) 49.34 (x72) 0.94 0.52 153
```

```profile
140.00:200.00 60.00, 47.30 (x348) 45.91 (x349) 36.65 (x94) 34.14 (x77) 39.20 (x64) 0.87 0.39 115
```

PE is busy 5.3 us more in the same 60 us, at a clock of 0.94 for 0.87, and POOL 10 us more. The two longest stands that remain:

```profile
152.42 0.55 PE L676 MATMUL psum<-w_hi_even,h_hi_even 128*128 128x256 f32 x1 [2.23 <-DVE h_lo_even L1022]
...
175.06 0.39 PE L613 MATMUL psum<-ident,tab 23*128 23x23 f32 x2 [2.92 <-DMA tab<-slots,col_i]
```

## Why the prediction was wrong, point by point

- **Attention gets longer (A): the direction held, the size was off by a factor of four, and this is the first step that failed.** Forecast 3.1, measured 12.8, of which 1.9 is the later start. Three terms of A were priced, and all three wrongly. A rank cost 0.38 a row tile, not 0.15, and ten of them lie in attention where I counted nine, 3.8 in all: in the steady part a tile takes 9.31 for 8.93, more than the 9.2 that I had named as a sign of being wrong. Its three products start 0.25 before the next one (112.80 to 113.05), and the low products behind them take 0.12 longer to hand over. I had divided a chain of like products by its length [rows 4]. `list_units(0)` cost PE 0.3 over such a tile, not 2.2: it began at 104.66, in time that DVE had idle. The end of the loop gave nothing back. DVE's idle time there, which I had read as nothing, was the slow adjacency load, and grew from 1.63 [rows 3] to 3.42.
- **What A left out is larger than what it priced wrongly.** From the first turn to the last product attention took 96.5 us before, 107.4 in the changed kernel, 102.1 with only the load in two, and 101.0 with the read and the turn moved as well. So 4.5 are ranks and lists, and 6.4 are waits that stand in no term. The first table is written by scatters, read back and turned in the middle of attention. I priced scatters as queue time of POOL (2.5 a pair; measured 2.36, 112.98 to 115.34) and never followed the wait of `read_table(0)`: 4.34 us, with the root of the next row tile behind it, with DVE's normed rows behind that, with SP's store and load behind those. PE's stand in front of the high products (1.74, in another run 3.97) stands in no term either. The prediction listed what queued behind instructions in the seam, and not in attention, where the change added its first waits on a DMA. What the runs show is the last link: the load's shape is worth 5.3 of the 6.4 us in attention, and 2.3 by the ratios. The read and the turn, alone or on top of the load, gave nothing that can be told; only with the seam's edits in place was the turn worth 2.8 (4.2 by the medians). That the table's trip is the root of the late load is read from the queues and from the run in which the load left 4.8 us earlier.
- **The first layer (B) held** relative to attention's end: 1.6 us behind it, forecast 1.9.
- **PE waits for the last rank (C): right in kind.** It was 1.70 instead of 3.5, and that was luck: attention was late. In the four runs whose last load landed sooner and in which POOL and DVE kept their order in the seam it was 5.0. The price of its second end, a clock of 0.50 and 5.44 for 3.84 in the next layer, I had only in the range.
- **The ladder (D): right at one place, wrong at another, and this is the second step that failed.** The stand before `layer2` of tile 3 came as told, 4.53 for 5. "The table itself is read by 160, so it isn't late" was false. The scatters were issued until 161.96, POOL stood 3.37 for their landing and read at 168.60, PE stood 2.23 for it at 173.49, and root 0, queued behind the read, made DVE stand 2.82. Behind the 4.53 the clock was low, and from 185.25 to the turn of tile 5 at 193.90 it took 8.65 us where I had 7.0. From attention's end to the add of tile 2 it took 51.8 us for a forecast of 48.8: 3 us too few here, 9.8 in A.
- **With A mended, D still fails.** In the run with the three edits of attention, attention ended at 140.3, 2.3 us behind my 138.0. The add of tile 2 came 54.3 us after that end (140.3 to 194.60), 5.5 more than forecast: 1.4 up to the last member row, 1.4 from there to `layer2` of tile 3, and 2.8 from there to the add. That kernel took 381.3. So a right price for attention alone would not have made the forecast right.
- **The clock** was to stay at 1.00 from 130 to 170 but for a dip. It stood at 0.71 from 140 to 150, at 0.83 from 150 to 160, and at 0.66 from 180 to 190.
- **The rivals.** Rival 3 (the second table late) has the right mechanism for the smaller part: its price was 6, and the whole stretch came out 3.0 longer than forecast, 5.5 with attention mended. Rival 4 (POOL the bound of attention) had the right engine and the wrong reason: a pair cost 2.4 to 3.3, not over 5.9, and waits in the queue did the harm, not its load. Rival 2 is seen at single rows and not as a sum. Rival 1 (the stands vanish, 367.7) is what the last run moves towards by reordering, at 373.5 and with stands of up to 2.92 left.
- **The range** was made from the costs that I had named. The term left out had no bound, so none of it was in the range.

## What to carry to other kernels

When a step adds a trip through DRAM (scatter, landing, read, landing), price the trip as a wait on every queue it passes, and list what stands behind that wait on each in-order engine before anything else is priced; here the issue time of the DMAs was 2.4 us and the waits on them 4.3. A consumer of such a trip belongs behind the longest independent work at hand, since the landing spreads by 2 us and a stand in front of full work is paid in full, and in two of the runs again through the clock. Where the rows of a tensor don't fill the last tile, look at how that tile's load is laid over the DMA engines: it may be hidden today and not after a change. Where one engine issues, computes and waits in a single order, try orders before adding cover: two more tiles of cover in one order gave nothing, and with them another order gave 4.4 us.

## What the runs showed of the hardware

- A pair of scatters of 128 rows of 8 bytes takes 2.4 us to issue in attention and up to 3.3 in the seam (158.67 to 161.96), and the read that waits for them begins 4.4 us behind the end of the second (115.34 to 119.69), 6.6 with w1 loads and a gather in flight (161.96 to 168.60, DMA share 0.73 in that stretch). A read of four rows of the table reaches PE 2.2 to 4.5 us after its issue where PE stands for it.
- A load of 74 rows keeps two of sixteen DMA engines busy: 391 KB take 11.3 us from issue until DVE goes on, where 677 KB in 128 rows land in 4.5.
- A gather takes 1.0 us to issue on POOL, and 1.35 beside DVE's w2 split (medians of 5 and 24 gathers of the changed kernel).
- Three products of 8 columns in a chain of wide ones cost PE 0.38 us, not the 0.11 of their share in a chain of their own.
- The granted clock fell to 0.50 (the lower level, 1.2 GHz) at 139 and 156, 1 us behind the stands that ended at 137.8 and 154.9, and at 183.6, inside the one that ended at 185.3. It did not fall behind the 1.74 at 122.1. At the same place it fell in the run with 3.97 (a mean of 0.83 from 120 to 130) and in one with only 1.47 (0.55 from 122 to 124). Between executions of one kernel the mean clock differs too (0.956 to 0.973 for 382.0 to 386.2 us); that such falls make up the spread is likely and not shown.
